# Key stores, third parts, routing and max passes of an attention-and-experts kernel moved to other places in its schedule

**Trace summary.** One profiled execution on the slowest core, in us unless ns is written; L12 is line 12 of the kernel. 1 busy time (PEld: TensorE's weight loads), 2 busy tenths in 40 slices (PEclk: granted clock), 3 DMA queues, 4 the chain that ended last, 5 costly groups with the idle time before them and its releaser, 6 DMA issues. The chain is left out here.

```text
span 155.0 us, 3851 instructions; the slowest of 8 cores (148.4 to 155.0 us)
## 1 busy us (share of the span) xinstructions
PE 138.2 (89%) x1490; PEld 100.2 (65%) x1490; DVE 112.9 (73%) x260; ACT 91.2 (59%) x167; POOL 78.9 (51%) x88
## 2 busy tenths in 40 slices
PE   6949999872699999898999999999999899999981
PEld 6848867641566767574777766677766566677750
DVE  5896998992369888937557994768697837638993
ACT  7637987656035354468858874424543457888920
POOL 7882891358025556359655620833281255466620
PEclk9986999998579999999999999999999999999998
DMA  5991996098999230012003746400100000000003
GB/s 148 222 213 19 267 302 138 6 252 174 230 314 298 90 88 18 0 25 91 4 4 108 174 115 157 126 0 2 39 16 0 0 13 0 4 6 4 0 4 135
DMA packets 20848, 14.75 MB, mean 95 GB/s; under 512 B 6751, under 2 KB 18910, under 8 KB 20830
## 3 DMA queue, kind: packets, MB, share of 16 engines
q1 hardware_dynamic: 19822, 11.95, 31.0%
q10 hardware_dynamic: 1008, 2.56, 5.8%
HBM read 9.27 MB, written 3.77 MB: 84 GB/s over the span
## 5 line engine op out<-in xcount | busy, mean ns | idle before, releaser
L540 POOL TENSOR_TENSOR HL<-HID,HH 128x512 fp32r<-128x512 f32 x34 | 43.8, 1288 | 48.2 <-ACT HH L1016 48.2
L1008 ACT ACTIVATE SG<-pR 128x512 f32<-128x512 f32 x34 | 20.2, 596 | 41.3 <-PE pR L632 41.1
L1230 DVE TENSOR_TENSOR HID<-pR,SG 128x512 f32<-128x512 f32 x34 | 23.4, 689 | 15.5 <-issue 9.6
L630 PE MATMUL pR<-xh,gu_hi 128*128 128x512 f32 x68 | 32.5, 478 | 2.1 <-DVE HID L1230 2.1
L632 PE MATMUL pR<-xh,gu_lo 128*128 128x512 f32 x68 | 27.3, 402 | 0.0
L631 PE MATMUL pR<-xl,gu_hi 128*128 128x512 f32 x68 | 27.1, 399 | 0.0
L1240 DVE TENSOR_TENSOR HID<-HID,pC 128x512 f32<-128x512 f32 x32 | 21.8, 682 | 6.8 <-PE pC L735 6.8
L1209 DVE TENSOR_REDUCE NM<-pF 128x4 f32<-128x512 f32 x32 | 20.6, 684 | 7.6 <-PE pF L698 7.5
L1016 ACT ACTIVATE HH<-HID 128x512 fp32r<-128x512 f32 x34 | 21.5, 632 | 2.3 <-DVE HID L1240 1.0
L1024 ACT ACTIVATE PT<-pF 128x512 f32<-128x512 f32 x32 | 17.5, 597 | 5.2 <-PE pF L792 5.0
L502 POOL TENSOR_TENSOR gu_lo<-w_raw,gu_hi 128x512 fp32r<-128x512 f32 (+1 forms) x9 | 11.0, 1222 | 16.7 <-ACT gu_hi L914 16.7
(11 more groups left out here) (140 smaller groups left out, 204.3 us busy)
## 6 DMA issues: line engine op xcount, KB each, us to landing
w_raw<-w_experts ACTq DMA_DIRECT2D x6, 384.0 KB, 3.7
QS<-q_dram SPq DMA_DIRECT2D x4, 384.0 KB, 7.4
KS<-k_dram SPq DMA_DIRECT2D x4, 384.0 KB, 7.7
KS<-k_dram SPq DMA_DIRECT2D x4, 288.0 KB, 8.0
k_dram<-KP SPq DMA_DIRECT2D x4, 256.0 KB, 4.4
w_raw<-w_experts SPq DMA_DIRECT2D x2, 384.0 KB, 6.7
KS<-maskb SPq DMA_DIRECT2D x2, 384.0 KB, 5.2
q_dram<-QP SPq DMA_DIRECT2D x2, 384.0 KB, 4.7
```

What stands on the lines that cost most here:

```text
L540: pool.tensor_tensor(HL[:, n % HH_SLOTS, :], HID[:, n % HID_SLOTS, :], HH[:, n % HH_SLOTS, :].bitcast(f32), ALU.subtract).then_inc(s_hl, 1)
L630: nc.tensor.matmul(dst, hi, m_hi, start=start, stop=False)
L1008: nc.scalar.activation(silu_at(n), gate_bank(n)[:, :], ACT.Silu).then_inc(s_sg, 1)
L1230: v.tensor_tensor(HID[:, n % HID_SLOTS, :], up_bank(n)[:, :], silu_at(n), ALU.mult).then_inc(s_h1, 1)
```

**Old kernel.**

| | us |
|---|---|
| median of 2 runs | 157.34 (156.12 to 158.57) |
| the profiled execution | 156.78 |
| its span, slowest core (core 2) | 155.0 |
| spans of the 8 cores | 148.4 to 155.0 |
| TensorE busy (core 2) | 138.2 (89%) |
| VectorE busy | 112.9 (73%) |
| ScalarE busy | 91.2 (59%) |
| GpSimd busy | 78.9 (51%) |
| mean granted TensorE clock, core 2 | 0.964 |

**Computes.**

```python
xn = _layernorm(x)                                   # x: 32 sequences x 256 x 128
q, k, v = xn @ Wq.T, xn @ Wk.T, xn @ Wv.T            # 16 heads of 8
k_pad = concat([last_k_init, k], axis=1); v_pad = concat([last_v_init, v], axis=1)
scores = einsum('blhd,blwhd->blwh', q, k_pad[:, idx]) * 8 ** -0.5   # window of 64 keys
attn_out = einsum('blwh,blwhd->blhd', softmax(scores, axis=2), v_pad[:, idx]) @ Wo.T

scores = sigmoid(xn @ gate_w.T); sc = scores + gate_bias            # 32 experts
group_scores = top_k(sc.reshape(-1, 8, 4), 2)[0].sum(-1)            # best 4 of 8 groups
tki = top_k(where(group_mask, sc, 0), 8)[1]                         # best 8 experts
combine = one_hot(tki) * (scores[tki] / scores[tki].sum() * 2.5)
routed = (silu(xn @ w_gate) * (xn @ w_up) * combine) @ w_down       # all 32 experts, dense
shared = (silu(xn @ sh_gate.T) * (xn @ sh_up.T)) @ sh_down.T
out = x + attn_out + routed + shared
```

**Modification.**

- The second half of the even key masks and the key-init parts are stored ahead of the q and k parts of block 0.
- The third parts of block 0 are computed on GpSimd, behind the clearing of V and ahead of the low parts of weight chunk 1; before, VectorE did it.
- The first two routing steps run on VectorE ahead of unit 0, the other four in units 0 to 3; before, the six ran in units 0 to 5. Their split on GpSimd moves from unit 6 to 4.
- On ScalarE the high parts of weight chunk 1 come behind the second parts and the router scores; the selection matrix moves from unit 1 to 4; chunk 2 is split at unit 4 and not at 5, the others as before.
- Values of block 0 move from units 3 and 4 to 1 and 2, of block 1 from 19 and 20 to 21 and 22.
- The max passes start at units 10 and 23 (before 8 and 21), the first burst is unit 20 (before 18), and the first weighted unit is step 10 (before 9).

```diff
--- before.py
+++ after.py
@@ -64,11 +64,12 @@
     WARM_UP = (13, 2, 3)
 
 
-    ATT_AT = {18: 0, 33: 1}
+    ATT_AT = {20: 0, 33: 1}
     PARTS_AT = 7
-    COMBINE_AT = 6
-    HIGH_AT = 1
-    FIRST_WEIGHTED = 9
+    COMBINE_AT = 4
+    SELECT_AT = 4
+    HIGH_AT = {4: 2, 9: 3, 13: 4, 17: 5, 21: 6, 25: 7, 29: 8}
+    FIRST_WEIGHTED = 10
     PACE = ((1, 1), (1, 1, 0), (2,))
     BURST_WEIGHTED = 8
     DOWN_LAG = 3
@@ -116,9 +117,9 @@
 
 
 
-    V_AT = {3: (0, 0), 4: (0, 1), 19: (1, 0), 20: (1, 1)}
-    ROWS_AT = {8: [("c", 0)], 16: [("m", 0)], 30: [("m", 1)]}
-    MAX_FROM = {8: 0, 21: 1}
+    V_AT = {1: (0, 0), 2: (0, 1), 21: (1, 0), 22: (1, 1)}
+    ROWS_AT = {9: [("c", 0)], 18: [("m", 0)], 31: [("m", 1)]}
+    MAX_FROM = {10: 0, 23: 1}
     MAX_STEP = 2
     MAX_AT = {n + i: (b, MAX_STEP * i, MAX_STEP * (i + 1))
               for n, b in MAX_FROM.items() for i in range(NT * NG // MAX_STEP)}
@@ -461,12 +462,12 @@
 
             sp.wait_ge(s_mask, 6)
             fill_even_masks(0, H // 2)
-            store_parts(0)
             fill_even_masks(H // 2, H)
 
             sp.wait_ge(s_ki, 4)
             for a in range(NPART):
                 store_rows(ki_dram, kip, a, K_ROWS[a], s_kid)
+            store_parts(0)
 
             sp.wait_ge(s_kmask, KEY_FILLS)
             sp.wait_ge(s_qfill, 2)
@@ -587,25 +588,22 @@
             pool.tensor_tensor(qk_lo[:, :], WF[:, 0:2 * P], qk_hi[:, :].bitcast(f32), ALU.subtract).then_inc(s_qkl, 1)
             weights_low(0)
             key_init_parts()
+            pool.memset(V[:, :, :], 0.0).then_inc(s_vz, 1)
+            front_part3(0, 0)
+            front_part3(0, 1)
             weights_low(1)
-            pool.memset(V[:, :, :], 0.0).then_inc(s_vz, 1)
             pool.wait_ge(s_vz, 1)
             for i in range(HG):
                 d0 = (i * DH + HALF) % (2 * HALF)
                 pool.memset(V[:, :, i * P:(i + 1) * P].rearrange("p u (g y) -> p u g y", y=HG * DH)[:, :, :, d0:d0 + DH],
                             1.0).then_inc(s_const, 1)
             for n in range(UNITS):
-                c = n // UPC + 1
-                split = n % UPC == HIGH_AT and GU_SLOTS <= c < NCH
-
-                if split and n not in ATT_AT:
-                    weights_low(c)
+                if n in HIGH_AT:
+                    weights_low(HIGH_AT[n])
                 if n == COMBINE_AT:
                     route_parts()
                 for w in weighted_at[n]:
                     low(w)
-                if split and n in ATT_AT:
-                    weights_low(c)
                 if n == PARTS_AT + 1:
                     front_part3(1, 0)
                     front_part3(1, 1)
@@ -1036,14 +1034,14 @@
             front_x(1)
             front_part1(0, 0)
             front_part1(0, 1)
-            weights_high(1)
             front_part2(0, 0)
             front_part2(0, 1)
             front_router()
+            weights_high(1)
             highs = []
             for n in range(UNITS):
                 silu(n)
-                if n == 1:
+                if n == SELECT_AT:
                     selection()
                 if n == PARTS_AT:
                     front_part1(1, 0)
@@ -1068,9 +1066,8 @@
                         if k % 2 == 1 and highs:
                             high(highs.pop(0))
                     nc.scalar.activation(first[:, :], ki[:, 0:1], ACT.Silu)
-                c = n // UPC + 1
-                if n % UPC == HIGH_AT and GU_SLOTS <= c < NCH:
-                    weights_high(c)
+                if n in HIGH_AT:
+                    weights_high(HIGH_AT[n])
             for h in highs:
                 high(h)
 
@@ -1098,11 +1095,6 @@
                 v.tensor_copy(KS[:, 1, h0:h1, :, :].rearrange("p h s r -> p (h s) r"),
                               maskb[:, :].rearrange("p (a r) -> p a r", a=1)
                               .broadcast_to([P, (h1 - h0) * SEQ, L])).then_inc(s_kmask, 1)
-
-            def front_part3(i):
-
-                dve.wait_ge(s_p2, i + 1)
-                v.tensor_tensor(part(i, 2), QKF[:, i, :], part(i, 1), ALU.subtract).then_inc(s_p3, 1)
 
             def front_variance(b):
                 tiles = range(b * NT, (b + 1) * NT)
@@ -1288,9 +1280,9 @@
             front_rest(0, 0)
             front_rest(0, 1)
             fill_odd_masks(H // 2, H)
-            front_part3(0)
-            front_part3(1)
-            routing = (route_scores, route_groups, route_top_groups, route_group_mask, route_experts, route_weights)
+            route_scores()
+            route_groups()
+            routing = (route_top_groups, route_group_mask, route_experts, route_weights)
             for n in range(UNITS):
                 for use in beside[n]:
                     if use[0] == "max":
```

**Forecast.** TensorE was taken to bound the kernel (138.2 of 155.0 us busy); 4.5 + 1.4 + 0.5 - 0.3 - 0.3 = 5.8 us off, so 157.3 becomes 151.5 us, range 148.5 to 155.0 us.

**Effect.** New time over old: 1.0085, so slower.

| | before | changed |
|---|---|---|
| median | 157.25 us | 158.45 us |
| ratio to before, 95% interval | | 1.0085 (1.006 to 1.0111) |
| span of the slowest core in the profile | 155.0 us | 156.7 us (core 6) |
| spans of the 8 cores | 148.4 to 155.0 us | 153.1 to 156.7 us |
| VectorE busy | 112.9 us | 116.6 us |

The changed kernel is 0.85% slower, where 5.8 us of gain were forecast. Medians in this document are over all executions, while ratios and their intervals leave out those in a second, slower state of the chip, so a ratio can differ from the quotient of two medians. The stack wait and the wait for the routing weights in unit 8 are gone, yet the first max pass starts at 45.68 us. That is 5.4 us later than on the slowest core before; two more units stand in front of it, but their twelve matmuls, 0.23 us apart at full clock, are only 2.8 us.

The account below looks back on a forecast made before the run.

Parts of the forecast that it names:

- third parts on GpSimd cost TensorE nothing: Front of the kernel, block 0: computing the third parts on GpSimd was priced at no cost to TensorE.
- The waits for VectorE: Units 6 to 8: waits summing to 1.6 us were counted as moved to units 4 to 7, with 0.3 us added.
- The later row maxima: Block 1: row maxima have two units before the second burst, not three, which may cost 0.3 us.
- The stack term: Unit 8: earlier key stack loads remove waits of 3.61 us (stack) and 0.89 us (routing weights), 4.5 us off.
- The clock term: Behind the unit 8 wait: about six large matmuls return to full clock, 1.4 us; small ones beside them, about 0.5 us.
- The other side that was named: First units: routing on VectorE holds gates back several microseconds, TensorE's clock falls, kernel ends at 158 us; no separate chance given.

**Why the prediction was wrong.**

**Main cause.** The change put two routing steps of VectorE ahead of its first product, and at the same moment third parts and a weight split on GpSimd. VectorE's small operations with two inputs in SBUF then stood still until each GpSimd operation ended: four of the six were held, and the six took 4.9 us instead of 1.5 us. The first product came at 24.66 us (20.26 us before), and TensorE waited 2.64 us at unit 2. Behind that wait the two slowest cores (156.6 and 156.7 us) ran near half clock from 25.4 to 31.6 us, about 2.7 us lost; a core with the same wait that kept its clock ended at 154.8 us. With one added wait that lets GpSimd start only behind those six operations, and VectorE's order unchanged, the kernel took 154.77 us instead of 158.45 us. With two further collisions taken out (the clearing of V on GpSimd beside VectorE's mask fills, a weight split beside the row maxima) it took 152.74 us, 4.5 us under the kernel before.

**The step that failed: "third parts on GpSimd cost TensorE nothing".** The term was put at nothing, with no look at what GpSimd's work does to VectorE beside it. The Trainium skill, "SBUF — State Buffer", section "Who interferes with whom", says that a VectorE instruction with two SBUF inputs contends with a GpSimd instruction that reads SBUF, not with one that only writes it. The traces agree on both halves: the score sum took 0.41 us in the kernel before beside the clearing of V (19.13 to 22.88 us, write only) and 1.39 us in the changed kernel beside a third part. VectorE's product, which reads PSUM, never grew (0.68 to 0.69 us). The trace of the kernel before held the sign already: on core 2 the same third part on VectorE took 1.23 us beside a GpSimd weight split, which itself took 1.73 us instead of 0.73 us, and the next one, beside the clearing of V, 0.68 us:

```profile
18.51 1.23 DVE L1105 TENSOR_TENSOR QP<-QKF,QP 128x512 bf16<-128x512 f32 x1
19.66 0.68 DVE L1105 TENSOR_TENSOR KP<-QKF,KP 128x512 bf16<-128x512 f32 x1
```

```profile
17.46 1.73 POOL L502 TENSOR_TENSOR d_lo<-w_raw,d_hi 128x256 fp32r<-128x256 f32 x1
```

**The waits for VectorE were to move, with 0.3 us added.** The forecast took 1.6 us of waits at units 6 to 8 as moved to units 4 to 7, 1.9 us in all. On the slowest core they came to 2.64 us at unit 2 and 0.42 us later, and about 2.7 us of lost clock, 5.8 us: the term was mis-sized by 3.9 us. A wait of 1.10 us for a Silu also came, since ScalarE builds the selection matrix (0.72 and 1.91 us) and splits a weight chunk ahead of it; a second slow stretch followed on that core (matmuls 0.43 us apart from 38.6 to 41.7 us).

**The later row maxima were to cost 0.3 us, at block 1.** Block 1 does cost 0.4 us (a wait for the stored rows ahead of the second burst). Missed was block 0: the max pass now ends in unit 17, where a weight chunk is split on GpSimd, so the splitting of the maxima was stretched in the same way (1.22 and 0.62 us for 0.23 and 0.20 us) and TensorE waited 2.0 us instead of 0.6 us. With that chunk split a unit earlier the wait was 0.68 us.

**The stack term was right in its mechanism; its size is less sure.** The forecast was that with the key-init parts stored earlier the key stack would land in time, and the wait of 3.61 us would go with the lower clock behind it. With the early stores alone, on the kernel before, no core waited for a stack and the time was 154.32 us; with the later places too it was 152.83 us, 4.3 us below the 157.1 us of the kernel before beside it. The ratio of that kernel to the one before, 0.9836 (0.9695 to 0.9977), gives 2.6 us, with 0.4 to 4.8 us as its interval. The forecast was 5.8 us in all; 1.4 us of what is missing are the stretched maxima. The first max pass starts at 38.90 us there (38.7 us forecast) and at 45.68 us in the changed kernel. The 3.61 us of stack wait in the sum was the slowest core's; the others waited 0.6 to 2.7 us. The clock term was read slightly too high: six matmuls were priced at 0.23 us each, the difference of their durations, but they start 0.43 us apart instead of 0.23 us, which is 0.20 us each, 1.2 us in all.

**The other side that was named** (routing ahead of the first units holds the gates, the clock falls, 158 us) is what the trace shows on the slowest cores, at 158.45 us; 158 us lies within 2% of the kernel before, an outcome that had a chance of 0.13. But the routing order alone was not the reason: with the same order and GpSimd held back the kernel took 154.77 us. How the 5.6 us between the changed kernel and the one with stores and places alone split between the collisions, the clock and ScalarE's order was not measured apart beyond the 3.7 us of the added wait.

**What to carry to other kernels.**

Before work goes to GpSimd, or a block of small VectorE operations is moved, lay the two engines' timelines over each other: a duration read from one place holds only beside the same neighbour. An operation that is several times longer than its twin elsewhere is waiting inside its bar; look for a GpSimd operation that ends just before it does. Change the schedule in parts that can be timed alone: here, by the medians, the early stores and later places gained 4.3 us and the rest of the change gave back 5.6 us.

**What the runs showed of the hardware.**

- VectorE operations with two SBUF inputs ended within 0.3 us behind a GpSimd operation, four times in a row, and took 0.80 to 1.39 us instead of 0.28 to 0.41 us. The Trainium skill, "SBUF — State Buffer", the same section, calls the shared port pair an exclusive lock; these ends agree. GpSimd pays as well: the first third part took 2.02 us beside a mask fill on VectorE and 1.17 us when held back.
- A plain bf16 copy on VectorE (the mask fill, 128x4096) is held up even by a GpSimd memset, which only writes: 3.23 us beside the clearing of V, 1.22 us when the clearing waits for it. A TENSOR_SCALAR with one SBUF input (128x64) grew too, beside a GpSimd weight split: 1.01 us instead of 0.18 us.
- The granted clock of TensorE fell to its lower level (1.2 GHz) right behind the wait of 2.64 us on core 6 of the changed kernel, but a wait of 2.65 us on core 7 of the same execution left it at 1.00. With three collisions taken out, waits of 2.2 to 2.8 us left it at 1.00 on six cores and lowered it on two (0.79 and 0.76 from 25 to 32 us). In two kernels whose waits there stayed under 1 us (the changed one with routing in the units, and the one with stores and places alone) it stood at 1.00 from 25 to 32 us on all cores.
